# Three-part bf16 exponent rows against fp32 rows, and the decayed state in SBUF instead of two PSUM banks

### What is the reference?

```python
h = one_hot(x) @ embedding
h = h + ssm(layernorm(h))
h = h + ffn(layernorm(h))      # both operands quantised to fp6 in blocks of 32
...
# ssm
x_inner, z = split(x @ W_in)
x_conv = silu(conv_b + causal_conv4(x_inner, conv_w))
delta_r, B, C = split(x_conv @ W_xproj)
delta = softplus(delta_r @ W_dt + b_dt)
A = -exp(A_log)
for t in range(length):
    decay = exp(delta[t][:, :, None] * A)
    state = decay * state + B[t][:, None, :] * x_conv[t][:, :, None]
    y[t] = sum(state * C[t][:, None, :], axis=-1) + x_conv[t] * D
out = (y * silu(z)) @ W_out
```

### Which lines change?

The three bf16 parts go: ln(delta) is written once in fp32, and four transfers per slot, one for each q, copy its rows from SBUF to SBUF; group q stands at partitions 32q to 32q+23 with its own copy of A_log and of the selector, and the matmul contracts 24 fp32 rows there. The split on GpSimd, the second logarithm on ScalarE, and the way through DRAM are gone. The decay multiplies the state in place in SBUF, and waits for the sums of the old state itself; before, the first add waited for them.

```diff
-    ROWS_V = PARTS * B8 + PARTS * NS
+    ROWS_V = B8 + NS
...
-        sel_v = sb("sel_v", [ROWS_V, NS, B8], bf16)
+        sel_v = sb("sel_v", [P, NS, B8])
...
-        ln_parts = sb("ln_parts", [P, PARTS, DI], bf16)
+        ln_sb = sb("ln_sb", [P, NT, DI])
...
-        rt = sb("rt", [ROWS_V, RING, Q, DI], bf16)
+        rt = sb("rt", [P, RING, DI])
...
-        g_ps = pb("g_ps", [P, 2, DI])
+        w_ps = pb("w_ps", [P, 2, DI])
...
+        def chain_rows(q):
+            return slice(BLK * q, BLK * q + ROWS_V)
...
-            for r in range(PARTS):
-                sp.dma_start(stage[32 * r:32 * r + NS, DI + DM:SPLIT], a_log_t).then_inc(split_rows, 16)
+            for q in range(Q):
+                sp.dma_start(rt[BLK * q + B8:BLK * q + ROWS_V, :, :],
+                             a_log_t.unsqueeze(1).broadcast_to([NS, RING, DI])).then_inc(a_placed, 16)
...
             def load_ln(s):
                 tile, half = divmod(s, 4)
                 n, j = divmod(tile, NT)
-                sp.wait_ge(ln_stored[j], 16 * (n + 1))
+                sp.wait_ge(ln_done, tile + 1)
                 if s >= RING:
                     sp.wait_ge(v_ready, 2 * (s - RING + 1))
-                rows = ln_rows[tile, :, half * BLK:(half + 1) * BLK, :].rearrange("r (b q) d -> r b (q d)", q=Q)
-                sp.dma_start(rt[0:PARTS * B8, s % RING, :, :].rearrange("p q d -> p (q d)"), rows)\
-                    .then_inc(rt_loaded[s % RING], 16)
+                for q in range(Q):
+                    first = half * BLK + q
+                    sp.dma_start(rt[BLK * q:BLK * q + B8, s % RING, :],
+                                 ln_sb[first:first + Q * (B8 - 1) + 1:Q, j, :]).then_inc(rt_loaded[s % RING], 16)
...
-            def store_ln(n, j):
-                sp.wait_ge(parts_ready, NT * n + j + 1)
-                sp.dma_start(ln_rows[NT * n + j].rearrange("r p d -> p r d"), ln_parts[:, :, :])\
-                    .then_inc(ln_stored[j], 16)
...
-            def split_ln(n, j):
-                done = NT * n + j
-                pool.wait_ge(ln_done, done + 1)
-                pool.tensor_tensor(dl[:, :], dl[:, :], ln_parts[:, 0, :], ALU.subtract).then_inc(rest1, 1)
-                pool.wait_ge(rest1, done + 1)
-                pool.tensor_copy(ln_parts[:, 1, :], dl[:, :]).then_inc(part2, 1)
-                pool.wait_ge(part2, done + 1)
-                pool.tensor_tensor(ln_parts[:, 2, :], dl[:, :], ln_parts[:, 1, :], ALU.subtract)\
-                    .then_inc(parts_ready, 1)
...
             def ln_delta(n, j):
                 tile = NT * n + j
                 act.wait_ge(delta_ready, tile + 1)
-                if j:
-                    act.wait_ge(ln_stored[0], 16 * (n + 1))
-                elif n:
-                    act.wait_ge(ln_stored[1], 16 * n)
-                act.activation(ln_parts[:, 0, :], dl[:, :], ACT.Ln).then_inc(ln_first, 1)
-                act.activation(dl[:, :], dl[:, :], ACT.Ln).then_inc(ln_done, 1)
+                if n:
+                    for r in range(RING):
+                        act.wait_ge(rt_loaded[r], 16 * Q * (tile - NT + 1))
+                act.activation(ln_sb[:, j, :], dl[:, :], ACT.Ln).then_inc(ln_done, 1)
...
             def exponents(p):
                 s, k = divmod(p, 2)
-                pe.wait_ge(rt_loaded[s % RING], 16 * (s // RING + 1))
+                pe.wait_ge(rt_loaded[s % RING], 16 * Q * (s // RING + 1))
                 if p:
                     pe.wait_ge(v_taken, p)
                 else:
                     pe.wait_ge(w_eff_copied, DT)
-                    pe.wait_ge(a_placed, 16 * PARTS)
+                    pe.wait_ge(a_placed, 16 * Q)
                     pe.wait_ge(sel_ready, 1)
                 for i in range(2):
-                    last = pe.matmul(v_ps[:, i, :], sel_v[:, :, :].rearrange("p n b -> p (n b)"),
-                                     rt[:, s % RING, 2 * k + i, :], start=True, stop=True)
+                    rows = chain_rows(2 * k + i)
+                    last = pe.matmul(v_ps[:, i, :], sel_v[rows, :, :].rearrange("p n b -> p (n b)"),
+                                     rt[rows, s % RING, :], start=True, stop=True)
                 last.then_inc(v_ready, 1)
...
             def decay(s, k):
                 p = 2 * s + k
                 dve.wait_ge(dec_ready, p + 1)
-                if p:
-                    dve.wait_ge(h_ready, 2 * p)
-                else:
+                pair = h[:, s % HALF, 2 * k:2 * k + 2, :]
+                if s >= HALF:
+                    dve.wait_ge(h_summed, Q * (s - HALF) + 2 * k + 2)
+                elif p == 0:
                     dve.wait_ge(state_cleared, STATES)
-                    dve.wait_ge(w_eff_copied, DT)
-                dve.tensor_tensor(g_ps[:, :, :], dec[:, p % DEC_RING, :, :], h[:, s % HALF, 2 * k:2 * k + 2, :], ALU.mult)\
-                    .then_inc(decayed, 1)
+                dve.tensor_tensor(pair, dec[:, p % DEC_RING, :, :], pair, ALU.mult).then_inc(decayed, 1)
 
             def add_input(s, q):
                 t, hf = divmod(s, HALF)
@@ -922,13 +888,11 @@
                 dve.wait_ge(decayed, 2 * s + q // 2 + 1)
                 if q == 0:
                     dve.wait_ge(xr_loaded[s % RING], 16 * (s // RING + 1))
-                    if s >= HALF:
-                        dve.wait_ge(h_summed, Q * (s - HALF + 1))
                     if s % PER_W == 0:
                         dve.wait_ge(bs_ready, n + 1)
                 step = (t % STEPS) * HALF + hf
                 dve.scalar_tensor_tensor(out=h[:, hf, q, :], in0=xr[:, s % RING, q, :],
-                                         scalar=bs[:, n % 2, step, q:q + 1], in1=g_ps[:, q % 2, :],
+                                         scalar=bs[:, n % 2, step, q:q + 1], in1=h[:, hf, q, :],
                                          op0=ALU.mult, op1=ALU.add).then_inc(h_ready, 1)
```

More of the change, by code:

```diff
@@ L7, in mamba_fp6_tower @@
 def mamba_fp6_tower(nc, ids, emb, w_in, conv_w, conv_b, w_bc, w_xd_t, w_dt, b_dt, a_log_t, d_skip,
-                    w_out, w_ffn, bias_ffn, x_rows, ln_rows, out):
+                    w_out, w_ffn, bias_ffn, x_rows, out):
     fp32 = mybir.dt.float32
@@ L69, in mamba_fp6_tower @@
         d_sb = sb("d_sb", [P, DT])
-        parts_sb = sb("parts_sb", [96, 2 * DI + DM], bf16)
+        parts_sb = sb("parts_sb", [96, DI + DM], bf16)
         ident = sb("ident", [P, P])
-        sel_v = sb("sel_v", [ROWS_V, NS, B8], bf16)
+        sel_v = sb("sel_v", [P, NS, B8])
         one3 = sb("one3", [96, P], bf16)
@@ L126, in mamba_fp6_tower @@
         wc = xr[:, 2, 2, 0:KT * DM].rearrange("p (a k) -> p a k", a=KT)
-        SPLIT = 2 * DI + DM
+        SPLIT = DI + DM
         stage = xr[0:96, 3, :, :].rearrange("p q d -> p (q d)")[:, 0:SPLIT]
+        def chain_rows(q):
+            return slice(BLK * q, BLK * q + ROWS_V)
         ids_loaded = sem("ids_loaded")
@@ L156, in mamba_fp6_tower @@
         x_stored = [sem(f"x_stored{k}") for k in range(NT)]
-        ln_stored = [sem(f"ln_stored{k}") for k in range(NT)]
         xr_loaded = [sem(f"xr_loaded{k}") for k in range(RING)]
@@ L180, in mamba_fp6_tower @@
         delta_ready = sem("delta_ready")
-        ln_first = sem("ln_first")
         ln_done = sem("ln_done")
-        rest1 = sem("rest1")
-        part2 = sem("part2")
-        parts_ready = sem("parts_ready")
         bc_ready = sem("bc_ready")
@@ L263, in _ @@
                 sp.dma_start(dst, src).then_inc(out_weights, 16)
[L264 to L269, removed]
             def load_x(s):
@@ L320, in _ @@
                     store_x(n, 0)
-                    store_ln(n, 0)
                 n = window_at(s, -3)
@@ L324, in _ @@
                     store_x(n, 1)
-                n = window_at(s, -1)
-                if n is not None:
-                    store_ln(n, 1)
                 n = window_at(s, -10)
@@ L401, in set_up @@
                 pool.memset(sel_v[:, :, :], 0.0).then_inc(sel_step, 1)
-                for r in range(PARTS):
-                    pool.wait_ge(sel_step, 1 + r)
+                for q in range(Q):
+                    pool.wait_ge(sel_step, 1 + 2 * q)
                     pool.affine_select(out=sel_v[:, :, :], in_=sel_v[:, :, :], compare_op=ALU.not_equal, fill=1.0,
-                                       base=-B8 * r, pattern=[[0, NS], [-1, B8]], channel_multiplier=1)\
+                                       base=-BLK * q, pattern=[[0, NS], [-1, B8]], channel_multiplier=1)\
                         .then_inc(sel_step, 1)
-                for r in range(PARTS):
-                    pool.wait_ge(sel_step, 1 + PARTS + r)
+                    pool.wait_ge(sel_step, 2 + 2 * q)
                     pool.affine_select(out=sel_v[:, :, :], in_=sel_v[:, :, :], compare_op=ALU.not_equal, fill=1.0,
-                                       base=-PARTS * B8 - NS * r, pattern=[[-1, NS], [0, B8]], channel_multiplier=1)\
-                        .then_inc(sel_step if r < PARTS - 1 else sel_ready, 1)
```

(19 more changed lines are left out.)

### Where does the old version spend its time?

One profiled execution on the slowest core, in us unless ns is written; L12 is line 12 of the kernel. 1 busy time (PEld: TensorE's weight loads), 2 busy tenths in 40 slices (PEclk: granted clock), 3 DMA queues, 4 the chain that ended last, 5 costly groups with the idle time before them and its releaser, 6 DMA issues.

```text
span 2100.5 us, 28484 instructions
## 1 busy us (share of the span) xinstructions
PE 1626.7 (77%) x9380; PEld 822.4 (39%) x9380; DVE 1925.2 (92%) x2932; ACT 1505.6 (72%) x1894; POOL 576.1 (27%) x504
## 2 busy tenths in 40 slices
PE   5788778778877877778777878878778877777764
PEld 3433334443443443334443343444333444343322
DVE  4689999999999999999999999999999999999994
ACT  3777777777777777777777777768678777777650
POOL 4222223232323232223232223233123323132211
PEclk9878999899999899989999989989899999999866
DMA  4777667767766766766776776776777776776760
GB/s 124 180 182 188 172 171 189 184 168 190 187 176 179 187 173 175 186 175 177 187 177 171 186 178 172 188 180 180 178 182 181 186 178 171 176 187 176 184 168 15
DMA packets 109074, 365.76 MB, mean 174 GB/s; under 512 B 10011, under 2 KB 60394, under 8 KB 75776
## 3 DMA queue, kind: packets, MB, share of 16 engines
q1 hardware_dynamic: 105856, 361.84, 67.9%
q0 software_dynamic: 3072, 2.10, 0.6%
HBM read 306.88 MB, written 50.33 MB: 170 GB/s over the span
## 4 chain that ended last, share of the span: by engine, by line
DVE 46%; PE 29%; issue 11%; ACT 7%; DMA 4%; POOL 1%; DVEq 0%; SPq 0%; POOLq 0%; ACTq 0%
DVE g_ps L916 18%; DVE h L930 16%; PE pj L749 8%; PE pj L691 7%; DVE xc L875 6%; PE y_ps L632 5%; PE v_ps L607 5%; ACT dec L454 4%; DMA rt<-ln_rows 3%; DVE dl L885 2%; ACT dec L458 1%; DVE st L848 1%; DMA e<-in_emb,ids_sb 1%; DVE v L968 1%; PE pj L715 1%
## 5 line engine op out<-in xcount | busy, mean ns | idle before, releaser
L930 DVE SCALAR_TENSOR_TENSOR h<-xr,bs,g_ps 128x512 f32<-128x512 f32 x1024 | 720.1, 745 | 18.2
L454 ACT ACTIVATE dec<-v_ps 128x1024 f32<-128x1024 f32 x512 | 524.8, 1025 | 244.2 <-PE v_ps L607 244.1
L916 DVE TENSOR_TENSOR g_ps<-dec,h 128x1024 f32<-128x1024 f32 x512 | 659.1, 1287 | 27.0 <-ACT dec L458 5.1
L458 ACT ACTIVATE dec<-dec 128x1024 f32<-128x1024 f32 x512 | 540.3, 1055 | 0.0
L607 PE MATMUL v_ps<-rt,sel_v 72*128 72x512 bf16 x1024 | 341.8, 418 | 221.9 <-ACT dec L454 184.1
L632 PE MATMUL y_ps<-h,cw 128*32 128x512 f32 x2048 | 304.7, 669 | 201.9 <-DVE h L930 201.6
L607 PEld LDWEIGHTS v_ps<-rt,sel_v 72*128 72x128 bf16 x1024 | 65.5, 98 | 591.3 <-issue 488.6
L691 PE MATMUL pj<-w_eff,xc 128*128 128x512 f32 x512 | 240.4, 614 | 0.0
L383 POOL TENSOR_TENSOR dl<-dl,ln_parts 128x512 f32<-128x512 f32 x64 | 87.3, 1364 | 368.9 <-ACT dl L516 368.9
L875 DVE SCALAR_TENSOR_TENSOR xc<-xi,conv_w_sb,xc 128x256 f32<-128x256 f32 x384 | 187.0, 556 | 0.0
L376 POOL TENSOR_TENSOR ve<-mv,ln_eps 128x2 f32<-128x2 f32 x32 | 33.7, 1055 | 534.1 <-DVE mv L851 534.1
(11 more groups left out here) (101 smaller groups left out, 1939.1 us busy)
## 6 DMA issues: line engine op xcount, KB each, us to landing
xr<-x_rows SPq DMA_DIRECT2D x256, 1024.0 KB, 7.2
ln_rows<-ln_parts SPq DMA_DIRECT2D x64, 384.0 KB, 8.7
rt<-ln_rows SPq DMA_DIRECT2D x256, 96.0 KB
x_rows<-xr_sb SPq DMA_DIRECT2D x64, 256.0 KB, 7.4
xi<-xi SPq DMA_DIRECT2D x31, 384.0 KB, 9.4
out<-e SPq DMA_DIRECT2D x64, 128.0 KB
w_in_sb<-in_w_in SPq DMA_DIRECT2D x1, 1024.0 KB
xr<-in_w_xd_t SPq DMA_DIRECT2D x1, 1024.0 KB, 7.4
```

Source lines behind the costliest of these rows:

```text
L454: act.activation(dec[:, p % DEC_RING, :, :], v_ps[:, :, :], ACT.Exp).then_inc(v_taken, 1)
L458: act.activation(dec[:, p % DEC_RING, :, :], dec[:, p % DEC_RING, :, :], ACT.Exp, scale=-1.0)\
L916: dve.tensor_tensor(g_ps[:, :, :], dec[:, p % DEC_RING, :, :], h[:, s % HALF, 2 * k:2 * k + 2, :], ALU.mult)\
L930: dve.scalar_tensor_tensor(out=h[:, hf, q, :], in0=xr[:, s % RING, q, :], scalar=bs[:, n % 2, step, q:q + 1], in1=g_ps[:, q % 2, :], op0=A ...
```

### How fast was the old version?

| what | before |
|---|---|
| median of three runs (range) | 2101.93 us (2100.67 to 2105.62) |
| the profiled execution: time, span | 2102.31 us, 2100.5 us |
| busy: PE, DVE, ACT, POOL | 1626.7, 1925.2, 1505.6, 576.1 us |
| mean granted TensorE clock | 0.894 |
| share of the DMA engines' time in queue 1 | 67.9% |
| POOL, the split into parts: L383, L385, L387 | 87.3, 67.3, 84.7 us (x64 each) |
| other POOL tensor operations of 128x512: L392, L397 | 60.2, 61.0 us (x32 each) |
| DVE, convolution L875, 128x256, both tensors in SBUF | 187.0 us, x384, mean 556 ns |
| DVE multiply of 128x512: L940 with one operand in PSUM; L968, an add all in SBUF | 687 ns; 693 ns |
| DVE decay L916, and the two adds L930 after it, with POOL idle | 1.23 us; 1.41 us for two |
| PE, L691: 8 fp32 instructions of 128 rows x 512 columns | 3.60 us |
| ACT, second logarithm L516 | 40.3 us, x64 |
| PE idle before L607 and before L632 | 221.9 and 201.9 us |
| DVE waits: all of the six longest entries | 104.6 us |

### What did the forecast say?

VectorE was taken to bound the kernel, with TensorE close to a second limit: 2102 - 90 (split gone) - 10 (add in SBUF) + 20 (TensorE's dense stretches) = 2022 us, range 1960 to 2095.

### Did it help?

New time over old: 1.098, so slower.

The kernel with the change took 2308.81 us (median of four runs, 2304.73 to 2309.32) beside 2101.3 us before: a ratio of 1.098, 95% interval 1.0959 to 1.1002. The forecast was 2022 us, faster; it is 207 us slower. That is close to the 2300 us which the prediction gave for its strongest way to the other side, but, as the trace shows, it did not come about in that way.

A forecast was written before the change was run, and what follows sets the result against it.

The forecast's parts named there:

- strongest way to the other side: On TensorE: row groups don't overlap, exponent pairs cost 614 us more, kernel ends near 2300 us; slower was given 0.16.
- VectorE bounds the kernel: Whole kernel: VectorE busy 1925.2 of 2100.5 us, so shortening its instructions shortens the kernel while TensorE keeps up.
- An exponent pair about 1.0 us; the row groups overlap: TensorE's four-instruction fp32 exponent pair: about 1.0 us against 0.60 before, because its two products use different row groups and banks.
- The rival of 1.8 us a pair: TensorE's four fp32 instructions run in sequence at 0.45 us each, kernel near 2300 us; slower was given 0.16.
- 205 us into some 420 us of idle time, give back 20: TensorE's 205 us of extra pair work mostly fits its idle time before L607 and L632; 20 us lost in dense stretches.
- The split costs VectorE about 90 us: GpSimd's split stretches VectorE's convolution steps and decays while it runs; removing it was to gain about 90 us.
- 128 us of stretching: All VectorE stretching, means against undisturbed lengths: 29 + 41 + 58 us; about 90 put down to the split.
- The add all in SBUF may save up to 30 ns; I count 10 us: VectorE's add with all operands in SBUF: up to 30 ns of 705 saved, at most 30 us, counted as 10.

### Why was the prediction wrong?

The main cause of the slowdown is that the fp32 exponent pair, more than twice as long on TensorE (1.06 us in place of 0.46), stands in a hand-over between TensorE and ScalarE that has only one pair of PSUM banks, so that TensorE's idle time could not take it in. Two runs show both halves. With the long pair kept and a second pair of banks to alternate with, the kernel took 2024.46 us in place of 2308.81 us (the spans differ by 281 us; some 64 of these are overlap between neighbouring pairs, which the second pair of banks also allows, and 217 are the wait and the clock). With the single pair of banks kept, and rows of bf16 rounded so that the pair is short, it took 2035.65 us. Only the two together are slow, and they were so each time: with a single pair of banks and bf16 products repeated until a pair took 0.90 and 0.97 us, the kernels took 2190.11 and 2203.45 us.

- **"VectorE bounds the kernel."** Right for the kernel before, where it was busy 1925.2 of 2100.5 us, and not for the kernel after, where the chain that ended last is 77% TensorE and 15% ScalarE and VectorE waits 172.4 us before one line for a projection.
- **"An exponent pair about 1.0 us; the row groups overlap."** Right for the kernel after: 1.06 us at full clock from the pair's start to the next product's. The growth was put too low all the same. The 0.60 us taken for the pair before is its length from start to end, with its neighbours overlapping it; from start to start it was 0.46 us in the mean. So the pairs cost 512 x 0.60 = 306 us more where 205 us had been put. Even 306 us would have fitted into 420 us, had all of it been free. The rival of 1.8 us a pair did not happen, though its time of 2300 us came out.
- **"205 us into some 420 us of idle time, give back 20."** This is the step that failed. The idle time was of two kinds. The 201.9 us before the state sum were slack, TensorE waiting for VectorE; they went to 10.4 us. The other 221.9 us were mostly spent waiting for ScalarE to read the one pair of banks. Such a wait does not shrink when the product behind it gets longer, since the product cannot begin any sooner: it was 184.1 us before and 214.2 us in the kernel after, and in the bf16 kernels with one pair of banks 188.9 us for a pair of 0.32 us and 219.8 us for a pair of 0.97 us. While ScalarE loads tables and does its SiLUs, TensorE stands still (3.72 us at one such place in the trace), and then the long pair and all that is queued behind it are late. With the second pair of banks the wait for ScalarE was 3.5 us. So TensorE, with 403 us more to do and 200 us of idle time given up for it, became the limit, and the span grew by the rest, 202 us.
- **The clock was left out of the sum.** After such waits TensorE's granted clock can be at its lower level, and part of the dense stretch behind then runs at half speed. At one place of the trace, after 0.82 us of work in 4 us, the next 7 us had 0.56, and the output projection took 5.44 us, against 3.71 us at full clock in the kernel with two pairs of banks. By the mean clocks, TensorE spent 599 us at the lower level after the change, 445 us before, and 332 us with two pairs of banks; in its busy time it was 546, 355 and 278 us. The 191 us more than before cost 96 us of the 403 us by which TensorE was busier; the longer pairs are the other 306. A low mean clock by itself did not make a kernel slow: the fast kernel with the short pair had 0.876, hardly more than the 0.870 of the slow one. That length is not all was also seen in bf16: products of the kernel with the change, in bf16 and issued four times over (0.97 us a pair), took 2203.45 us, 168 us more than when issued once, but 105 us less than the fp32 kernel with 1.06 us a pair. Some 46 us of the 105 is length, and the clock, at the lower level 147 us longer in the fp32 kernel, accounts for about the rest. Why the fp32 kernel's clock dips more often is not settled.
- **"The split costs VectorE about 90 us" and "128 us of stretching".** Right in kind, and nearly half as much again as was measured. Without the split and with the decayed state still in PSUM, the decays fell from 659.1 to 628.2 us and the convolution from 187.0 to 156.3 us, 62 us in all. The prediction's terms for all stretching were 29 us for the decays, 58 for the convolution and 41 for the adds; leaving out the split gave back 31, 31 and nothing. The mean of 745 ns is the add's plain length, and 1.41 us for two is less than twice that because the second begins before the first has ended; the adds took 720.1 us with the split and without it. The gain itself was real: the kernel with the short pair was 3.2% faster than the one before.
- **"The add all in SBUF may save up to 30 ns; I count 10 us."** Wrong in sign. (The 693 ns that it set beside a multiply's 687 is the time of an add.) Two adds alone take 1.41 us in either place. With both tensors in SBUF they are stretched beside GpSimd's tensor operations (two took 2.99 us there), which with the product in PSUM they are not: in the kernel before, with only the decay moved into place, all adds took 847.8 us in place of 720.1 us, and the kernel 2178.51 us in place of 2103.76 us. In the full change the split has gone and TensorE is the limit, and the same move costs 13 us (2308.81 against 2295.35 us with the product back in PSUM). The Trainium skill, "SBUF — State Buffer", "Who interferes with whom", has this: a VectorE instruction with two SBUF inputs contends with a GpSimd instruction that reads SBUF, and one with at most one SBUF input (outside the two-port modes) does not. The traces agree, with 847.8 against 720.1 us.

### What carries over to other kernels?

Before idle time of an engine is counted as room for a longer instruction, look at what ends it: time spent waiting for a buffer that the next engine must first read does not take in a longer producer, and with one buffer the two engines' times add up. Then a second buffer can be worth as much as the shorter instruction: here both brought the same kernel from 2309 us to 2024 and 2036 us. And an operand in PSUM can be what keeps a VectorE instruction out of GpSimd's way.

### What was not expected of the hardware?

- Waiting cost TensorE more through its clock than as time: when the wait for the banks went, its idle time fell by 83 us and its busy time, for the same products, by 198 us, some 134 of them through the clock and some 64 because pairs could overlap.
- The clock fell to its lower level not only after long idleness. In the kernel after, TensorE had been busy 3.79 of 5 us ahead of 1109 us, with a single wait of 1.2 us in them, and the next 4 us were granted 0.57.
- An add with one operand in PSUM took 720.1 us over 1024 instructions whether GpSimd was busy 576.1 or 325.4 us beside it; with both in SBUF, 763.1 us beside the lighter load and 847.8 us beside the heavier.
- Fp32 products of 24 rows in two row groups overlapped: 1.06 us for four instructions, and 0.32 us for the two of bf16, against 0.44 us in most places for two bf16 products of 72 rows.
